# Expert tiles gathered from the token rows by an index product, similarity products placed in the routing stage, and no zero products in the attention

## The diff under test

The zeroing of `x_rows`, the sixteen scatters and the 23 reloads are gone. SyncE stores the normalised rows in token order, one store for each of the four graphs. VectorE splits each slot into a tile and a row (`at_tile`, `at_row`), makes a one-hot of the row (`hot`, 128 columns for each of 16 groups of choices) and a table with the token's number where the tile fits (`token`, 2 x 23 columns, both in bf16), and 16 products on TensorE add up, for each row of each tile, the token that belongs there (`find_rows`). VectorE turns that into `row_id`, and GpSimd gathers each tile from `x_rows` by it, the first three ahead and the rest between the splitting of attention weights. Rows of padding get token 0 instead of zeros. The similarity features are computed half before and half after the ranking, two similarity tiles before the index products and six after them. The first head product into each bank now opens it, instead of a product with zeros. `raise` moves the placement of `w_all` in SBUF.

```diff
@@ -195,7 +196,9 @@
         g_pos = sb_early("g_pos", [P, 2, N])
+        sb_early("raise", [P, SPARE])
         w_all = sb_early("w_all", [P, E0, 3, GU])
+        hot = sb_early("hot", [P, K0 * T, P], BF16)
         early.close()
...
@@ -224,7 +227,14 @@
         tally = sb_sparse("tally", [P, 4, E0])
-        ends = sb_sparse("ends", [P, TILES, E0])
+        ends = flat(actT)[:, K0 * T * TILES:(K0 * T + E0) * TILES].rearrange("p (j e) -> p j e", e=E0)
+        tile_hot = flat(actT)[:, 0:K0 * T * TILES].rearrange("p (n j) -> p n j", j=TILES)
+        token = sb_sparse("token", [P, K0 * T, 2 * TILES], BF16)
+        at_f = sb_sparse("at_f", [P, K0, T])
+        at_tile = sb_sparse("at_tile", [P, K0 * T])
+        at_row = sb_sparse("at_row", [P, K0 * T])
+        low_id = sb_sparse("low_id", [P, TILES])
+        row_id = sb_sparse("row_id", [P, TILES], I32)
         owner = sb_sparse("owner", [P, TILES])
...
@@ -284,13 +293,13 @@
-        x_rows = nc.dram_tensor("x_rows", (TILES * P, D), F32, kind="Internal").ap()
+        x_rows = nc.dram_tensor("x_rows", (T * P, D), F32, kind="Internal").ap()
         y_rows = nc.dram_tensor("y_rows", (TILES * P, D), F32, kind="Internal").ap()
...
             "x_in", "ident_in", "const_in", "gat_in", "gat1_in", "sim_in", "w_all_in", "before_in",
-            "zero_out", "xg_in0", "xg_in1", "xg_in2", "y_out0", "y_out1", "y_out2",
+            "xg_in0", "xg_in1", "xg_in2", "y_out0", "y_out1", "y_out2",
             *(f"tok_in{t}" for t in range(T)),
...
@@ -444,9 +453,6 @@
-            sp.wait_ge(S["row_zeroed"], 1)
-            for j in range(TILES):
-                sp.dma_start(x_rows[j * P:j * P + P, :], sq[:]).then_inc(S["zero_out"], 16)
             for e in range(E0):
...
@@ -490,30 +496,28 @@
+            def store_graph(b):
+
+                sp.wait_ge(S["norm_done"], NT * b + NT)
+                sp.dma_start(x_rows[NT * b * P:(NT * b + NT) * P, :].rearrange("(u p) c -> p u c", p=P),
+                             norm[:, NT * b:NT * b + NT, :]).then_inc(S["rows_out"], 16)
+
+            for b in range(B - 1):
+                store_graph(b)
             sp.wait_ge(S["x1_added"], B)
+            sp.dma_start(before[:], before_in).then_inc(S["before_in"], 16)
+            store_graph(B - 1)
             sp.dma_start(rq[:], rope_q).then_inc(S["att_in"], 16)
             sp.dma_start(rk[:], rope_k).then_inc(S["att_in"], 16)
-            sp.dma_start(before[:], before_in).then_inc(S["before_in"], 16)
             load_queries(0)
-
-            def load_rows(j):
-                if j >= 3:
-                    sp.wait_ge(S["xg_turned"], j - 2)
-                sp.dma_start(xg[:, j % 3, :], x_rows[j * P:j * P + P, :]).then_inc(S[f"xg_in{j % 3}"], 16)
...
-            sp.wait_ge(S["rows_lead"], 16 * LEAD)
-            sp.wait_ge(S["rows_out"], 16 * (K0 * T - LEAD))
-            for j in range(3):
-                load_rows(j)
             for j in range(TILES):
                 store_rows(j)
-                if j + 3 < TILES:
-                    load_rows(j + 3)
...
@@ -539,20 +543,29 @@
         def _(pe):
-            def similarity():
-                pe.wait_ge(S["sim_in"], 48)
-                pe.wait_ge(S["rows_lead"], 16 * LEAD)
+            def features_of_sim(half):
+
                 for j in range(2):
-                    for half in range(2):
-                        pe.matmul(bank[4 + 2 * j + half][0:FC, :], wqk[:, j, :], ctx_all[:, 512 * half:512 * half + 512],
-                                  start=True, stop=True).then_inc(S["qk_ready"], 1)
-                pe.wait_ge(S["qk_copied"], 4)
-                for t in range(T):
-                    if t >= 4:
-                        pe.wait_ge(S["sim_copied"], t - 3)
-                    pe.matmul(bank[4 + t % 4][:, 0:N], qkT[:, 0, t * P:t * P + P],
-                              qkT[:, 1, t // NT * N:t // NT * N + N], start=True, stop=True
-                              ).then_inc(S["sim_ready"], 1)
+                    pe.matmul(bank[4 + 2 * half + j][0:FC, :], wqk[:, j, :], ctx_all[:, 512 * half:512 * half + 512],
+                              start=True, stop=True).then_inc(S["qk_ready"], 1)
+
+            def similarity(t):
+
+                pe.wait_ge(S["qk_copied"], 2 if t < 2 else 4)
+                if t >= 4:
+                    pe.wait_ge(S["sim_copied"], t - 3)
+                pe.matmul(bank[4 + t % 4][:, 0:N], qkT[:, 0, t * P:t * P + P],
+                          qkT[:, 1, t // NT * N:t // NT * N + N], start=True, stop=True
+                          ).then_inc(S["sim_ready"], 1)
+
+            def find_rows():
+
+                for n in range(K0 * T):
+                    if n % T == 0:
+                        pe.wait_ge(S["place_done"], n // T + 1)
+                    mm = pe.matmul(bank[2][:, 0:2 * TILES], hot[:, n, :], token[:, n, :],
+                                   start=n == 0, stop=n == K0 * T - 1)
+                mm.then_inc(S["idx_ready"], 1)
...
@@ -831,6 +844,8 @@
                         pe.wait_ge(S["hgT_copied"], j)
+                    else:
+                        pe.wait_ge(S["sim_copied"], T)
                     for c in range(I0 // P):
...
@@ -846,7 +861,7 @@
                 pe.wait_ge(S["owner_done"], 1)
-                pe.wait_ge(S["sim_copied"], T)
+                pe.wait_ge(S["sim_copied"], T - 3)
                 turn_rows(0)
...
@@ -952,14 +967,11 @@
                         pe.wait_ge(S["normT_copied"], 2 * T)
-                    if r == 0:
-                        pe.wait_ge(S["nought_set"], 1)
-                        pe.matmul(W_BANK[b2][:], nought[:, 0:P], nought[:], start=True, stop=False)
                     for nt in range(NT):
...
                             [o_ring[:, u % O_RING, j, nt * P:nt * P + P] for j in range(2)],
-                            [wo_r[:, g % 2, j, r, :] for j in range(2)], False, r == REP - 1 and nt == NT - 1)
+                            [wo_r[:, g % 2, j, r, :] for j in range(2)], r == 0 and nt == 0, r == REP - 1 and nt == NT - 1)
                     mm.then_inc(S["o_used"], 1)
...
@@ -986,8 +998,15 @@
             graph_attention()
+            pe.wait_ge(S["sim_in"], 48)
+            features_of_sim(0)
             rank_slots()
-            similarity()
+            features_of_sim(1)
+            for t in range(2):
+                similarity(t)
+            find_rows()
+            for t in range(2, T):
+                similarity(t)
             sparse_mixture()
...
@@ -1280,16 +1299,16 @@
+            def copy_sim_features(half):
+
+                for j in range(2):
+                    act.wait_ge(S["qk_ready"], 2 * half + j + 1)
+                    act.activation(qkT[:, j, 512 * half:512 * half + 512], bank[4 + 2 * half + j][0:FC, :], ACT.Copy
+                                   ).then_inc(S["qk_copied"], 1)
+
...
-                act.wait_ge(S["sim_in"], 48)
                 act.activation(gam[:, 1:2], gam[:, 0:1], ACT.Sigmoid).then_inc(S["gam_done"], 1)
-
-                for j in range(2):
-                    for half in range(2):
-                        act.wait_ge(S["qk_ready"], 2 * j + half + 1)
-                        act.activation(qkT[:, j, 512 * half:512 * half + 512], bank[4 + 2 * j + half][0:FC, :], ACT.Copy
-                                       ).then_inc(S["qk_copied"], 1)
                 for t in range(T):
...
@@ -1305,7 +1324,12 @@
             act.activation(route[:, 0, :, 0:E0], route[:, 0, :, 0:E0], ACT.Exp).then_inc(S["rexp_done"], 1)
-            for p in range(len(WQK_PARTS)):
+            act.wait_ge(S["sim_in"], 48)
+            copy_sim_features(0)
+            for p in range(3):
+                high_weights(0, p)
+            copy_sim_features(1)
+            for p in range(3, len(WQK_PARTS)):
                 high_weights(0, p)
...
@@ -1393,14 +1417,6 @@
-            pool.wait_ge(S["zero_out"], 16 * TILES)
-            pool.wait_ge(S["slot_done"], 1)
-            for k in range(K0):
-                for t in range(T):
-                    pool.indirect_dma_start(
-                        out=x_rows, out_offset=bass.IndirectOffsetOnAxis(ap=slot[:, k, t:t + 1], axis=0),
-                        in_=norm[:, t, :], in_offset=None).then_inc(S["rows_lead" if k * T + t < LEAD else "rows_out"], 16)
-
...
@@ -1436,12 +1452,28 @@
-            for p in range(len(WQK_PARTS)):
+            def gather_rows(j):
+
+                if j >= 3:
+                    pool.wait_ge(S["xg_turned"], j - 2)
+                pool.indirect_dma_start(
+                    out=xg[:, j % 3, :], out_offset=None, in_=x_rows,
+                    in_offset=bass.IndirectOffsetOnAxis(ap=row_id[:, j:j + 1], axis=0)).then_inc(S[f"xg_in{j % 3}"], 16)
+
+            pool.wait_ge(S["rows_out"], 16 * B)
+            pool.wait_ge(S["idx_done"], 1)
+            for j in range(3):
+                gather_rows(j)
+            for p in range(2):
                 low_weights(0, p)
...
```

(48 more changed lines are left out.)

## The computation

```python
...
def reference(x, ctx_512, ...):
    ...
    x = x + _L0_xattn_ref(ctx_512, _layernorm(x, axis=-1), ...)
    x = x + _L0_ffn_ref(_layernorm(x, axis=-1), ...)
    x = x + _L1_xattn_ref(ctx_512, _layernorm(x, axis=-1), ...)
    x = x + _L1_ffn_ref(_layernorm(x, axis=-1), ...)
    return x

def _L0_ffn_ref(hidden_states, w_router, w_gate, w_up, w_down):
    ...
    probs = jax.nn.softmax(router_logits, axis=-1)
    top_vals, top_idx = jax.lax.top_k(probs, TOP_K)
    out = jnp.zeros_like(x)
    for e in range(NUM_EXPERTS):
        w_e = jnp.sum(jnp.where(top_idx == e, top_vals, 0.0), axis=-1)
        g = x @ w_gate[e] * GATE_MULT
        u = x @ w_up[e]
        h = jax.nn.silu(g) * u @ w_down[e] * DOWN_MULT
        out = out + w_e[:, None] * h
    return out.reshape(orig_shape)

def _L1_xattn_ref(h, adj_raw, Wq, Wk, gamma_raw):
    ...
    sim = jnp.einsum('bhnd,bhmd->bnm', Q, K) / (jnp.sqrt(jnp.float32(d)) * H)
    k = max(1, int(n * TOP_K_RATIO))
    topk_vals = jax.lax.top_k(sim, k)[0]
    threshold = topk_vals[:, :, -1:]
    sparse_mask = (sim >= threshold).astype(sim.dtype)
    A_learned = jax.nn.sigmoid(sim) * sparse_mask
    A_learned = (A_learned + jnp.swapaxes(A_learned, -1, -2)) * 0.5
    gamma = jax.nn.sigmoid(gamma_raw)
    return (1.0 - gamma) * adj_raw + gamma * A_learned
```

## Baseline

| what | value |
|---|---|
| time, median of 3 runs | 1138.37 us (1137.56 to 1141.92) |
| profiled execution, its own time | 1142.99 us |
| profiled execution, its span | 1141.2 us |
| TensorE busy | 1045.9 us (92%) |
| VectorE busy | 847.6 us (74%) |
| ScalarE busy | 605.4 us (53%) |
| GpSimd busy | 415.2 us (36%) |
| granted TensorE clock, 205 to 241.2 us | 0.50 |
| granted TensorE clock, 241.2 to 248.5 us | 0.69 |
| granted TensorE clock, 248.5 to 377 us | 1.00 |
| eight matmuls of the similarity features (L547) | 7.05 us in all, from 225.64 us |
| one multiply of hidden rows, VectorE, 128x512 f32 (L1762) | 687 ns |
| one comparison, VectorE, 128x184 f32 (L1683) | 0.34 us |
| one row scatter on GpSimd (L1400) | 0.96 us, and 0.30 us to the next |
| landing of the sixth scatter | 2.40 us after its issue began |

### One profiled run, no edit

How to read it: one execution, slowest core, us unless ns; L and a number is a source line. 1 busy time by engine, 2 the same in 40 slices (tenths; PEclk the granted TensorE clock), 3 DMA queues, 4 the chain that set the end, 5 groups by cost and what they waited for, 6 DMA issues and landing times.

```text
span 1141.2 us, 20328 instructions
## 1 busy us (share of the span) xinstructions
PE 1045.9 (92%) x6046; PEld 851.3 (75%) x6046; DVE 847.6 (74%) x2613; ACT 605.4 (53%) x1686; POOL 415.2 (36%) x358
## 2 busy tenths in 40 slices
PE   5999988399999458999999999999998999999997
PEld 3556565246666247899999999999987888888886
DVE  6878687427775478977777777777777888888887
ACT  3578585243333238777777777777864222222221
POOL 4688686360000433332333333322322232323321
PEclk9999697569999769999999999999999999999999
DMA  8900000311111221101011010000010111111111
GB/s 251 373 15 1 1 2 1 104 56 45 43 47 47 69 98 38 47 1 38 6 43 38 1 34 1 2 1 2 2 42 15 43 42 55 41 55 41 45 52 37
DMA packets 55459, 53.46 MB, mean 47 GB/s; under 512 B 5536, under 2 KB 48864, under 8 KB 55376
## 3 DMA queue, kind: packets, MB, share of 16 engines
q1 hardware_dynamic: 52560, 46.87, 13.0%
q0 software_dynamic: 1536, 4.20, 1.1%
q10 hardware_dynamic: 1280, 1.38, 0.5%
HBM read 43.25 MB, written 9.18 MB: 46 GB/s over the span
## 4 chain that ended last, share of the span: by engine, by line
PE 75%; POOL 8%; DVE 7%; issue 4%; ACT 4%; DMA 2%; another core or an unknown queue 0%; ACTq 0%; DVEq 0%; POOLq 0%
PE bank L57 13%; PE bank L58 13%; PE bank L59 13%; PE bank L921 7%; PE bank L942 5%; PE bank L818 4%; PE bank L843 4%; PE bank L826 3%; PE bank L931 3%; POOL rest L1362 3%; PE bank L943 2%; POOL alpha L1365 2%; PE bank L616 1%; PE bank L900 1%; POOL g_pos L1340 1%
## 5 line engine op out<-in xcount | busy, mean ns | idle before, releaser
L1435 POOL TENSOR_TENSOR rot_s<-swap,rq 128x512 f32<-128x512 f32 x64 | 88.4, 1382 | 198.5 <-ACT swap L1214 198.5
L1090 ACT ACTIVATE silu<-bank 128x512 f32<-128x512 f32 x66 | 39.5, 599 | 173.5 <-PE bank L59 173.5
L1962 DVE TENSOR_TENSOR o_ring<-bank,o_ring 128x256 fp32r<-128x256 f32 x128 | 54.3, 424 | 83.8 <-ACT o_ring L1243 83.0
L1227 ACT ACTIVATE prob<-prob,pmin 128x128 f32<-128x128 f32 (+1 forms) x256 | 113.2, 446 | 2.8 <-DVE pmin L1943 2.8
L921 PE MATMUL bank<-kv,norm 128*128 128x128 f32 (+1 forms) x512 | 106.5, 331 | 6.2 <-DVE norm L1936 6.1
L1784 DVE SCALAR_TENSOR_TENSOR xs<-bank,wt,xs 128x256 f32<-128x256 f32 x264 | 109.0, 475 | 0.1
L1383 POOL TENSOR_TENSOR gate_r<-gate_w,gate_r 128x256 fp32r<-128x256 f32 x31 | 36.4, 1175 | 177.2 <-ACT gate_r L1083 177.2
L1243 ACT ACTIVATE o_ring<-bank 128x256 fp32r<-128x256 f32 x128 | 48.4, 378 | 80.1 <-PE bank L943 79.9
L57 PE MATMUL bank<-wo_r,o_ring 128*128 128x256 f32 x256 | 84.1, 328 | 0.0
L1943 DVE CUSTOM_DVE_ANT_0 prob<-bank,causal 128x128 f32<-128x128 f32 (+1 forms) x256 | 80.1, 350 | 0.3 <-PE bank L921 0.2
L1955 DVE TENSOR_SCALAR prob<-prob,pinv 128x128 f32<-128x128 f32 (+1 forms) x256 | 75.9, 339 | 4.6
(11 more groups left out here) (287 smaller groups left out, 3119.0 us busy)
## 6 DMA issues: line engine op xcount, KB each, us to landing
gate_w<-in_Wg SPq DMA_DIRECT2D x33, 128.0 KB, 2.1
up_w<-in_Wu SPq DMA_DIRECT2D x33, 128.0 KB, 2.2
down_w<-in_Wd SPq DMA_DIRECT2D x33, 128.0 KB, 2.2
w_all<-in_w_gate SPq DMA_DIRECT2D x8, 512.0 KB, 10.2
w_all<-in_w_up SPq DMA_DIRECT2D x8, 512.0 KB, 10.4
w_all<-in_w_down SPq DMA_DIRECT2D x8, 512.0 KB, 10.5
wq_g<-in_Wq SPq DMA_DIRECT2D x4, 1024.0 KB, 5.6
wo_g<-in_Wo SPq DMA_DIRECT2D x4, 1024.0 KB, 5.5
```

What stands on the lines that cost most here:

```text
L1227: ins = act.activation(prob[:, u % 4, nt * P:nt * P + (nt + 1) * P], prob[:, u % 4, nt * P:nt * P + (nt + 1) * P], ACT.Exp, bias=pmin[:, u ...
L1435: pool.tensor_tensor(rot_s[:, m % 2].rearrange("p (b n) -> p b n", b=2), swap[:, m % 2].rearrange("p (b n) -> p b n", b=2), bcast(tab[:, 1 ...
```

## Timing with the edit

| | median | runs |
|---|---|---|
| before | 1140.14 us | 1137.56 to 1142.23, 4 runs |
| after | 1122.11 us | 1117.49 to 1124.29, 4 runs |

The account below looks back on a forecast made before the run. The prediction saw no engine full ahead of the first expert product, with scatters and late similarity tiles as the waits, and TensorE full behind it. 13.5 + 1 + 3.7 = 18 us gave 1120 us, range 1114 to 1126.

Parts of the forecast that it names:

- Routing: Ahead of the first expert product: scatters gone, features in idle time, start near 229 instead of 242.46 us, 13.5 us won.
- The clock: TensorE's clock, at half before the first tile, may rise sooner with steadier work: up to 2 us, counted as 1.
- The zero products: In the attention: sixteen 512-column products leave a full TensorE, their neighbours 0.23 us apart, 3.7 us won.
- The gathers in the tiles: Expert tiles: gathers 3 to 22, about 1 us each, land in under 3 us, two tiles ahead, no cost.
- The reversal that the forecast named: Expert tiles: the ring of three fails to hide gathers, 23 waits of some 3.7 us, 85 us, 1205 us; slower 0.02.

Follow-up runs that it names:

- The first comparison: The kernel after the whole change against the kernel before: 1122.11 us beside 1140.14 us, ratio 0.9842.
- the second: The kernel after once more, unchanged, beside the kernel before on one chip: 1124.64 us beside 1139.48 us, ratio 0.9870.

## Review

### Why the forecast of 18 us less was right, and where its terms were off

**The main cause.** Between the router's last logit products and the first expert product the kernel before took 36.27 us, and after the change 21.27 us: 15.0 us less, and the same 21.27 in a second execution. TensorE is full over the tiles behind it (117.00 of 117 us), so this moves on to the end. Two chains met ahead of the first expert product, and each hid the other: sixteen scatters on GpSimd, the reload behind them, and ScalarE's similarity tiles, which had been held back until six scatters had landed. With the similarity moved early and the scatters kept, the stretch was 35.39 us and the time 1137.98 beside 1138.98 us; with the gather and the similarity products kept late, 29.99 us and 1132.01 beside 1138.98 us. One half wins 0.9 us, the other 6.3, both 15.0. The 7.8 us that neither has alone are the point of the change.

**Routing, forecast 13.5 us, measured 15.0.** The forecast had some 5 us of VectorE work for the index in place of the scatters, a gather hidden behind it, and six similarity tiles on ScalarE as the last wait before the first expert product. The mechanism was right: the index took VectorE about 5 us (from `at_f` at 212.22 to the last one-hot at 217.07 us), the first gather was hidden, and ScalarE's chain of similarity tiles ended last. The last tile left ScalarE at 223.90 us, 20.86 behind the logits, where the forecast had 228 - 206.19 = 21.8; the other 0.6 us is that the first tile was already turned when ScalarE came to it, so that the expert product started 0.4 us later and not 1.

**The clock, forecast 1 us won, measured 0.8 us lost.** This step failed, in sign. The forecast held that steadier work ahead of the tiles would lift TensorE's clock sooner. The granted clock over the first 7.3 us from the first expert product was 0.78 before and 0.67 in two executions after, and the tiles took 136.98 us before, 137.76 and 137.74 after. Where the similarity products ran in one piece just ahead of the tiles (before, and with them put late) it was 0.78 and 0.79; with 16 us of idle TensorE ahead of the tiles (early products, scatters kept) 0.70. The tiles followed the clock: 136.87 us at 0.79 with the products late, though the gathers ran between them, and 137.56 us at 0.70 with the scatters kept. So the lost 0.8 us goes with the clock and not with the gathers or the moved weights. In pieces, with idle time of TensorE between them, the clock stayed at half until 4.9 us into the tiles (4.8 to 5.5 in three more executions of that order), instead of 3.2 before and 3.0 with the products late. Why it came back later is open; no run was made to test it by itself. The Trainium skill, "TensorE: Matmul & The Clock Gate", section "What's actually happening", puts the clock down to how busy TensorE has recently been; by that rule work in one piece should bring the clock back sooner than work in pieces, and the traces agree; but it would also put the start behind 16 us of idle TensorE last, and that one had 0.70 against 0.67, so the rule alone doesn't give the order.

**The zero products, forecast 3.7 us, measured 1.8 to 1.9.** The forecast took sixteen products at 0.23 us each, all on a full TensorE. The price of one was right: in the later blocks each pair cost 0.43 us, 0.21 each. What was wrong is that all sixteen count. With the zero products put back alone, most of the second half of the first block (from the 33rd to the 57th of its 64 score products) took 20.06 us, and without them 21.52, so 1.5 us were given back. There VectorE is nearly full beside TensorE: before, 18.70 of 20 us, against 14.97 in a later block. Without the zero products three of its steps lay full length beside multiplies of GpSimd and took 1.58, 1.36 and 1.25 us; with them they met these in part or not at all and took 0.55, 0.88 and 0.36. So VectorE's work took longer, and TensorE waited for VectorE. That GpSimd's work is what stretches them is read from these traces and was not tested by a run. The share of 388.49 of 390 us, on which the forecast rested, says that TensorE was full, and not how close the next engine was. That a bank needs no zeros to open it is in keeping with the Trainium skill, "PSUM — Partial Sum Buffer", section "The four PSUM rules": the first product of a group clears the written-marks of the whole bank, so a later product onto untouched columns overwrites. No row here shows those marks.

**The gathers in the tiles, forecast no cost.** Right: they landed 2.9 us after issue (median; 4.2 at most), two tiles ahead, and TensorE was busy 117.00 of 117 us with GpSimd at 15.75. With the gathers in place and the clock back as early as before, the tiles took 136.87 us against 136.98. The reversal that the forecast named, 85 us of waits for gathers, didn't come.

**What the total owes to chance.** The terms that the change owns sum to 15.0 - 0.8 + 1.9 = 16.1 us. The first comparison gave 18.0 us (15 to 21), the second 14.8 us (ratio 0.9870, 0.9847 to 0.9894), so 16 is in both. The two first profiles differ by 3.15 us more ahead of the routing, in a stage that the change touches only through its transfers (no stores of zeros, and the stores of the rows near its end). With the stores of zeros put back, the last logit products started at 193.72 us, against 206.19 before, and 203.04 and 200.32 after. So this part isn't shown to come from the stores. The terms of the forecast add up to 18.2 us, 2 us more than the change owns. That it met a measured 18.0 is in part luck: the clock and the zero products fell 3.6 us short, routing made up 1.5 of it, and the difference ahead of the routing the rest.

### What to carry to other kernels

When several chains run into one point, take the end of each from the trace, not only the one that came last: moving one of two near-equal chains won 0.9 us here, the other 6.3, both 15.0. That TensorE is full, 99.6% over 390 us, says nothing of how close the next engine is: in one half block VectorE was busy 18.70 of 20 us, and what TensorE shed there was given back. Read the busy time of all engines by stretch before counting such a gain in full. For a gain of one or two per cent, compare stage by stage between the same events of several executions; the totals carry differences of the clock in stages whose computation the change leaves as it is.

### What the runs showed of the hardware

The graph attention, the same compute code in all seven profiled executions, reached its last logit products between 193.72 and 206.19 us. What differs is when the granted clock was down: for the same 1,089 products up to there TensorE was busy 174.42 us in the slowest and 161.28 in the fastest, while ScalarE's busy time was 132.1 and 131.7. One product of the same shape, in the graph attention, took these times: the kernel before at 61.96 us, and after at 61.30 us.

```profile
61.96 0.79 PE L602 MATMUL bank<-st_parts,ind 48*128 48x512 f32 x1
```

```profile
61.30 0.50 PE L615 MATMUL bank<-st_parts,ind 48*128 48x512 f32 x1
```

The granted clock is recorded as rising to 1.00 at 68.2 us in the one and at 55.1 us in the other, so that these are the lengths at half and at full clock. The Trainium skill, "TensorE: Matmul & The Clock Gate", section "What's actually happening", says that one kernel, run again, runs a different number of products before its clock rises. The two traces of the kernel after agree: the first recorded rise was at 55.1 us in one and at 42.1 in the other, and the last logits started 2.7 us apart. Over all seven, a stage of about 200 us differs by up to 12.5 us, over 1% of the whole time.

An indirect transfer of 128 rows of 1 KB held GpSimd for 0.95 us as a gather and 0.96 as a scatter (the first of a row 1.22 and 1.25), with 0.30 us between two. So what the gather saved on GpSimd is their number ahead of the first tile, one instead of sixteen; in all there are more of them, 23 against 16.

A VectorE step that overlaps a GpSimd multiply can take several times as long. The scaling of the probabilities (128x128 f32, L2004 after) took 0.29 to 0.36 us in 241 of 256 cases in the trace of after, and 0.45 to 1.38 us in the other 15. All 15 ran beside work of GpSimd, and of the 241 only 9 did.
